# Hyena, feed-forward, attention and experts: the second batch's in-projection and the order of the first two turns

**Trace summary.** How to read it: one execution, slowest core, us unless ns; L and a number is a source line. 1 busy time by engine, 2 the same in 40 slices (tenths; PEclk the granted TensorE clock), 3 DMA queues, 4 the chain that set the end, 5 groups by cost and what they waited for, 6 DMA issues and landing times.

```text
span 648.8 us, 11062 instructions
## 1 busy us (share of the span) xinstructions
PE 547.0 (84%) x3658; PEld 405.9 (63%) x3658; DVE 436.8 (67%) x1380; ACT 250.7 (39%) x498; POOL 297.6 (46%) x360
## 2 busy tenths in 40 slices
PE   4646987999989998999989999968769799999773
PEld 2335766757856865865866775754524578887551
DVE  3867554847786886886797787654664765554495
ACT  2503403533543542552651553334234555553000
POOL 1152003203402762671672482483664466777393
PEclk9857988999999999999999999989879999999797
DMA  8999970000000020030020011010572665622892
GB/s 328 390 289 315 387 267 0 2 1 2 1 2 0 22 85 1 0 105 0 0 84 19 0 58 36 1 46 25 202 271 78 216 184 196 198 95 104 332 418 68
DMA packets 45143, 78.30 MB, mean 121 GB/s; under 512 B 3941, under 2 KB 35467, under 8 KB 44592
## 3 DMA queue, kind: packets, MB, share of 16 engines
q1 hardware_dynamic: 34848, 55.56, 25.3%
q0 software_dynamic: 7104, 16.98, 7.5%
q10 hardware_dynamic: 3152, 5.26, 2.3%
HBM read 37.09 MB, written 43.98 MB: 125 GB/s over the span
## 4 chain that ended last, share of the span: by engine, by line
PE 52%; DVE 20%; ACT 8%; issue 7%; POOL 7%; DMA 4%; DVEq 0%; POOLq 0%; ACTq 0%
PE ps L790 8%; PE ps L718 6%; PE ps L801 5%; ACT store_c L537 5%; PE ps L847 4%; PE ps L1017 3%; PE ps L859 3%; PE ps L991 3%; PE ps L975 2%; PE ps L741 2%; PE ps L763 2%; PE ps L817 2%; POOL xtok L1648 2%; PE ps L1041 2%; DMA out<-mix_lnE 1%
## 5 line engine op out<-in xcount | busy, mean ns | idle before, releaser
L1722 POOL DMA_INDIRECT xdisp<-send,slots x84 | 86.7, 1032 | 27.1 <-issue 27.1
L537 ACT ACTIVATE store_c<-ps 128x1024 f32<-128x1024 f32 x64 | 62.0, 1022 | 66.4 <-PE ps L847 66.4
L1733 POOL DMA_INDIRECT routed<-mix_gy,mix_where x64 | 62.8, 980 | 29.3 <-issue 24.2
L801 PE MATMUL ps<-w_sb,hT 128*128 128x256 f32 x256 | 62.2, 393 | 2.2 <-DVE hT L1256 2.2
L790 PE MATMUL ps<-x1hi,w13hi 128*128 128x256 f32 x256 | 60.9, 320 | 2.8 <-DVE hT L1256 2.6
L718 PE MATMUL ps<-xT,win 128*128 128x256 f32 (+1 forms) x192 | 51.9, 418 | 9.3 <-ACT uc L474 3.4
L801 PEld LDWEIGHTS ps<-w_sb,hT 128*128 128x128 f32 x256 | 48.0, 194 | 16.0 <-issue 7.2
L1655 POOL TENSOR_TENSOR rstdA<-mvA,ln_eps 128x2 f32<-128x2 f32 x8 | 1.5, 194 | 114.3 <-DVE mvA L1164 114.3
L790 PE MATMUL ps<-x1lo,w13hi 128*128 128x256 f32 x256 | 51.9, 284 | 0.0
L790 PE MATMUL ps<-x1hi,w13lo 128*128 128x256 f32 x256 | 51.8, 284 | 0.0
L718 PEld LDWEIGHTS ps<-xT,win 128*128 128x128 f32 x192 | 38.0, 206 | 20.5 <-ACT uc L474 6.2
(11 more groups left out here) (259 smaller groups left out, 1218.2 us busy)
## 6 DMA issues: line engine op xcount, KB each, us to landing
routed<-send SPq DMA_DIRECT2D x1, 12288.0 KB, 80.3
xdisp<-send SPq DMA_DIRECT2D x1, 8832.0 KB, 48.0
mix_gx<-xdisp SPq DMA_DIRECT2D x16, 552.0 KB, 4.1
mix_wex<-in_wexp SPq DMA_DIRECT2D x1, 6144.0 KB, 20.6
mix_wex<-routed SPq DMA_DIRECT2D x4, 1536.0 KB, 21.7
xtok<-in_x SPq DMA_DIRECT2D x1, 2048.0 KB, 18.4
w13raw<-in_w SPq DMA_DIRECT2D x2, 1024.0 KB, 21.1
out<-mix_lnE ACTq DMA_DIRECT2D x8, 256.0 KB, 3.1
```

Of the source, the lines that this page charges most:

```text
L537: nc.scalar.activation(prob[n % 2][:, 2 * p:2 * p + 2, :], ps[:, 3 + 2 * p:5 + 2 * p, :], ACT.Exp)\
L801: last = mm(halves(bank[1])[:, t, :], hT[:, h, t * P:(t + 1) * P], w2_sb[:, h, :], start=h == 0, stop=h == HT - 1)
L1722: Gp.indirect_dma_start(out=xdisp, out_offset=bass.IndirectOffsetOnAxis(ap=to[:, t, k:k + 1], axis=0), in_=row[:, t, :], in_offset=None, b ...
L1733: Gp.indirect_dma_start(out=routed, out_offset=bass.IndirectOffsetOnAxis(ap=where[:, j, i:i + 1], axis=0), in_=gy[:, j % YBUF, i, :], in_o ...
```

**Timings so far.**

| | before |
|---|---|
| median of 3 | 651.51 us |
| profiled execution | 651.19 us, its span 648.8 us, mean granted TensorE clock 0.952 |
| busy | PE 547.0 us (84%), VectorE 436.8, ScalarE 250.7, GpSimd 297.6 |
| first turn | 0 to about 54.5 us |
| second turn | about 54.5 to 101.6 us |
| one convolution operation (L1181) | 480 ns on average; a batch has 12 of this and the next form |
| one projection operation (L718) | 418 ns on average, x192 in the run |
| batch two's output projection (L763 x8) | 91.77 to 93.77 us |
| w2 arrives | 13.6 us after its issue at 3.05 us |

**Reference program.**

```python
u = x @ in_proj_w.T + in_proj_b                 # block 1 (A): 256 -> 768
uc = causal depthwise conv of width 3 over u    # + short_b
x0, x1, v = split(uc)
v = fftconv(v * x1, k, filter_bias)             # k: a small sine network times a decay
block1 = (v * x0) @ out_proj_w.T + out_proj_b
hidden = fwht(silu(x @ W1.T) * (x @ W3.T))      # block 2 (B): 256 -> 1024
block2 = hidden @ W2.T
block3 = rmsnorm(attention(x) @ Wo)             # block 3 (C)
block4 = shared(x) + top-6-of-64 experts(x)     # block 4 (R, then X)
```

**Patch.** The projection of the second batch (`N.u0` to `N.u2` on TensorE, `N.e*` on ScalarE, `N.c0`, `N.c1` on VectorE) moves from the second turn into the first, among the first batch's steps, in PSUM banks 3, 6 and 7; the first batch uses banks 0, 4 and 5. The matmuls of the filter network are issued in the middle of a projection. The lower halves of w1 and w3 are made in four pieces at other places, the three w2 stages become `F.8`, `F.10` and `F.11`, the first of them in the first turn, and the bias additions are split 4 and 12 instead of 2 and 14, the 12 behind the first batch's layer norm. The second turn has an order of its own, in which the first spectrum product is a step by itself (`A.Yr`). In the final stage a semaphore is merged into another, with no other effect. Turns three and later keep their order.

```diff
-        FIRST = """F.0 A.u0 F.1 A.c0 A.u1 F.2 A.c1 A.u2 F.3 A.c2 A.vT A.real F.6 F.4 F.5 A.imag A.mix F.7 A.back A.out
-                   A.ln1 A.ln2 A.tr F.8""".split()
-        SECOND = [step for at_turn in ORDER for step in (at_turn,) + (("F.9",) if at_turn == "B.up3" else ())]
+        FIRST = """F.0 F.1 A.u0 A.u1 F.2 A.c0 A.c1 A.u2 F.3 F.8 A.vT F.12 A.c2 A.real F.4 F.5 A.imag A.Yr F.6 N.u0 N.u1
+                   A.mix F.13 N.e0 N.c0 A.back N.e1 N.c1 F.14 A.out N.u2 A.ln1 F.15 A.ln2 F.7 A.tr N.e2""".split()
+        SECOND = """F.10 A.vT B.up0 A.real B.up1 A.imag F.11 B.up2 B.up3 F.9 A.Yr B.up4 B.up5 A.mix B.up6 B.up7 A.c2
+                    A.back B.down0 B.down1 A.out A.ln1 A.ln2 B.down2 B.down3 B.ln1 A.tr B.ln2 B.tr""".split()
...
-                    n = {"F": 0, "H": 0, "K": 0, "X": 0, "A": a, "B": b, "C": c, "R": r, "S": s, "T": r}[step[0]]
+                    n = {"F": 0, "N": 1, "H": 0, "K": 0, "X": 0, "A": a, "B": b, "C": c, "R": r, "S": s, "T": r}[step[0]]
...
+
+        def at_second(b):
+            return isinstance(b, int) and b == 1
+
+        def a_bank(b, k):
+
+            return bank[((0, 4, 5, 0), (3, 6, 7, 4))[b][k] if isinstance(b, int) and b < 2 else 0]
...
-                at(act, "a_full", b, part + 1, 9)
-                ago(act, "a_yx" if part == 2 else "a_vT", b, 1, 1)
+                at(act, "a_proj", b, part + 1, 3)
+                ago(act, "a_yx" if part == 2 else "a_Yi", b, 1, 1)
+                columns = halves(a_bank(b, part))
                 for q in range(2):
...
-                    nc.scalar.activation(u[:, m, 2:L + 2], halves(bank[0])[:, q, :], ACT.Identity,
+                    nc.scalar.activation(u[:, m, 2:L + 2], columns[:, q, :], ACT.Identity,
...
             steps["F.6"] = lambda _: w13_upper()
+            steps["F.12"] = lambda _: a_u(0, 2)
+            steps["A.u2"] = lambda b: None if at_first(b) else a_u(b, 2)
+            steps.update({f"N.e{k}": lambda b, k=k: a_u(b, k) for k in range(3)})
             steps["F.9"] = lambda _: w2_back()
...
-                        last = mm(view[:, 1, :], mat[wide], taps[:, 0, :], start=False, stop=True)
-                    last.then_inc(i_pe, 1)
+                        mm(view[:, 1, :], mat[wide], taps[:, 0, :], start=False, stop=True).then_inc(i_pe, 1)
...
             def hadamard():
 
                 pe.wait_ge(i_w2, 6)
+                at(pe, "a_u", 1, 3, 3)
+                at(pe, "a_vtok", 1, 1, 1)
                 for q in range(HT // 2):
...
-                pe.wait_ge(i_w13, 2)
+                pe.wait_ge(i_w13, 4)
...
             def a_u(b, part):
-                a_wait(b, part)
-                if at_first(b) and part == 0:
-                    pe.wait_ge(s_u, 32)
+                if at_first(b):
+                    if part == 0:
+                        pe.wait_ge(s_u, 32)
+                elif at_second(b):
+                    if part == 0:
+                        pe.wait_ge(s_xT, 16)
+                else:
+                    a_wait(b, part)
                 for q in range(2):
                     m = 4 - 2 * part + q
                     for c in range(DT):
-                        last = mm(halves(bank[0])[:, q, :], win[:, c, m * P:(m + 1) * P], xT0[:, c, toks(b)],
+                        last = mm(halves(a_bank(b, part))[:, q, :], win[:, c, m * P:(m + 1) * P], xT0[:, c, toks(b)],
                                   start=c == 0, stop=c == DT - 1)
-                last.then_inc(S["a_full"], 1)
+                    if at_first(b) and q == 0:
+                        f_pe(part + 1)
+                last.then_inc(S["a_proj"], 1)
...
             def a_vT(b):
-                a_wait(b, 3)
+                if at_first(b):
+                    at(pe, "a_u", 0, 1, 3)
+                elif at_second(b):
+                    at(pe, "a_u", 0, 2, 3)
+                else:
+                    a_wait(b, 3)
                 at(pe, "a_vT", b, 1, 1)
...
                 a_wait(b, 4 + k)
+                if at_second(b) and k == 0:
+                    at(pe, "a_x1T", 0, 1, 1)
...
-            def w13_rest(q):
+            def w13_rest(q, c):
                 dve.wait_ge(i_w13hi, q + 1)
-                V.tensor_tensor(w13lo[:, q, :, :], w13raw[:, q, :, :], w13hi[:, q, :, :].bitcast(F32), ALU.subtract)\
+                V.tensor_tensor(w13lo[:, q, c, :], w13raw[:, q, c, :], w13hi[:, q, c, :].bitcast(F32), ALU.subtract)\
                     .then_inc(i_w13, 1)
 
-            def w2_across():
-
-                dve.wait_ge(s_w2l, 16)
-                src, dst = w2_sb, w2_tmp
-                for n, step in enumerate((1, 2, 4)):
-                    s = src[:, :, :].rearrange("p (o two i) d -> p o two (i d)", two=2, i=step)
-                    d = dst[:, :, :].rearrange("p (o two i) d -> p o two (i d)", two=2, i=step)
-                    V.tensor_tensor(d[:, :, 0, :], s[:, :, 0, :], s[:, :, 1, :], ALU.add).then_inc(i_w2, 1)
-                    V.tensor_tensor(d[:, :, 1, :], s[:, :, 0, :], s[:, :, 1, :], ALU.subtract).then_inc(i_w2, 1)
-                    dve.wait_ge(i_w2, 2 * n + 2)
-                    src, dst = dst, src
+            def w13_both():
+                for c in range(DT):
+                    w13_rest(0, c)
+
+            def w2_across(n):
+
+                if n == 0:
+                    dve.wait_ge(s_w2l, 16)
+                else:
+                    dve.wait_ge(i_w2, 2 * n)
+                src, dst = (w2_sb, w2_tmp) if n % 2 == 0 else (w2_tmp, w2_sb)
+                step = 1 << n
+                s = src[:, :, :].rearrange("p (o two i) d -> p o two (i d)", two=2, i=step)
+                d = dst[:, :, :].rearrange("p (o two i) d -> p o two (i d)", two=2, i=step)
+                V.tensor_tensor(d[:, :, 0, :], s[:, :, 0, :], s[:, :, 1, :], ALU.add).then_inc(i_w2, 1)
+                V.tensor_tensor(d[:, :, 1, :], s[:, :, 0, :], s[:, :, 1, :], ALU.subtract).then_inc(i_w2, 1)
...
 
             def a_conv(b, part):
-                ch = chains["A"]
-                if part == 0:
-                    ch.begin(b)
                 at(dve, "a_u", b, part + 1, 3)
                 for q in range(2):
                     m = 4 - 2 * part + q
-                    ch.link(V.scalar_tensor_tensor(out=uc[:, m, :], in0=u[:, m, 1:L + 1], scalar=sw[:, 1, m:m + 1],
-                                                   in1=uc[:, m, :], op0=ALU.mult, op1=ALU.add))
-                ch.settle()
+                    last = V.scalar_tensor_tensor(out=uc[:, m, :], in0=u[:, m, 1:L + 1], scalar=sw[:, 1, m:m + 1],
+                                                  in1=uc[:, m, :], op0=ALU.mult, op1=ALU.add)
+                last.then_inc(S["a_conv"], 1)
+                at(dve, "a_conv", b, 2 * part + 1, 6)
                 for q in range(2):
                     m = 4 - 2 * part + q
-                    ins = V.scalar_tensor_tensor(out=uc[:, m, :], in0=u[:, m, 0:L], scalar=sw[:, 0, m:m + 1],
-                                                 in1=uc[:, m, :], op0=ALU.mult, op1=ALU.add)
-                    if q == 0:
-                        ch.link(ins)
-                ins.then_inc(S["a_conv"], 1)
+                    last = V.scalar_tensor_tensor(out=uc[:, m, :], in0=u[:, m, 0:L], scalar=sw[:, 0, m:m + 1],
+                                                  in1=uc[:, m, :], op0=ALU.mult, op1=ALU.add)
+                last.then_inc(S["a_conv"], 1)
                 if part == 1:
-                    ch.settle()
-                    at(dve, "a_conv", b, 2, 3)
+                    at(dve, "a_conv", b, 4, 6)
+                    ago(dve, "a_full", b, 1, 6)
                     V.tensor_tensor(vT[:, :, :], uc[:, 4:6, :], uc[:, 2:4, :], ALU.mult).then_inc(S["a_vT"], 1)
...
                 at(dve, "a_Vi", b, 1, 1)
-                ago(dve, "a_full", b, 7, 9)
+                ago(dve, "a_full", b, 4, 6)
+                chains["A"].begin(b)
...
-                     "A.c2": lambda b: a_conv(b, 2), "A.imag": a_Yr, "A.mix": a_Yi, "A.back": a_yx, "A.ln1": a_ln, "A.ln2": a_ln2,
+                     "A.c2": lambda b: a_conv(b, 2), "A.imag": lambda b: None if isinstance(b, int) and b < 2 else a_Yr(b), "A.Yr": a_Yr, "A.mix": a_Yi, "A.back": a_yx, "A.ln1": a_ln, "A.ln2": a_ln2,
...
-                if isinstance(b, int) and b < 2:
-                    dve.wait_ge(i_bout, b + 1)
+                at(dve, "a_full", b, 5, 6)
+                if isinstance(b, int) and b < 3:
+                    dve.wait_ge(i_bout, (1, 1, 2)[b])
...
-            steps.update({f"F.{6 + q}": lambda _, q=q: w13_rest(q) for q in range(2)})
+            steps.update({"F.13": lambda _: w13_both(), "F.14": lambda _: w13_rest(1, 0), "F.15": lambda _: w13_rest(1, 1)})
+            steps.update({f"N.c{k}": lambda b, k=k: a_conv(b, k) for k in range(2)})
...
-            steps["F.8"] = lambda _: w2_across()
+            steps.update({step: lambda _, n=n: w2_across(n) for n, step in enumerate(("F.8", "F.10", "F.11"))})
...
```

(56 more changed lines are left out.)

**Forecast.** No engine was taken as saturated up to 101.6 us; the path runs from engine to engine. Gaining 2 us in the first turn, 13 in all by turn three, carried through, gave 638.5 us, from 634.5 to 643.5.

**Effect.** Run time went down by 2.5%.

The kernel takes 636.42 us (median of 4, 633.47 to 638.73) against 651.77 us, a ratio of 0.9753 with a 95% interval of 0.9711 to 0.9795. The profiled execution took 637.25 us with a span of 635.3 us, 13.5 us less than the span before.

What follows compares the result with a forecast made beforehand.

Steps and rivals of the forecast that it cites:

- First turn, predicted to end near 52.3 us: First turn: a walk through the new order in place ends it near 52.3 us, 2 us gained.
- The reason given first: First turn: 12 bias additions on GpSimd go behind the first layer norm, whose power waited behind 14 taking 11.56 us.
- the other reason given: First turn: the filter's second layer starts after half a projection; no size of its own given.
- the walk through the order: Second turn: spectrum product right behind the Hadamard step begins near 62 us, inverse transform near 71.5, turn three near 87 to 89.
- dangers for the other side: Second turn: additions stretch VectorE's operations, TensorE stays at half clock, in-order queues stall; 13 us eaten, 653 us; slower 0.03.
- Turn three, predicted to start at 87 to 89 us: Start of turn three's projection on TensorE: 87 to 89 us in place of 101.6, so 13 us in all.
- The terms taken as separate: Second turn no longer holds three projections (3.37, then about 2 us each), two convolutions, their product and the first w2 stage.
- The gain carries through: Later turns: they keep their work and order, zeroing traffic is not waited for, so the 13 us should carry through.

**Why the prediction was right, and where its steps were off.**

The prediction was 638.5 us with 634.5 to 643.5; measured were 636.4. The direction, the size and the place (the second turn's chain, cut short ahead of turn three) were right. That the size came out so near is in part luck: turn three started later than forecast, and a faster clock, which the sum didn't hold, made up for it.

**Main cause.** The second turn was one chain through all engines, and the change shortens it in two ways that help each other. The second batch's projection and two convolutions run in the first turn; and the second turn has an order in which the spectrum product starts at 65.1 us in place of 79.4 and the inverse transform at 75.1 in place of 89.1, ahead of half the down projection. Turn three's first up-projection starts at 91.7 us in place of 105.2, which is the whole gain of 13.5 us. With the projection alone put back into the second turn it starts at 103.7; with the old order alone put back, at 101.4; with both, at 105.3. The first of these figures holds a loss that is not the projection's own: the 12 bias additions stood beside the convolutions and slowed them. With the projection put back and the additions ahead of the layer norm, as before the change, the up-projection starts at 99.1. So without the projection's move the rest of the change is worth 6.1 us, and the move 7.4 more. With the old order in place the move is worth only 3.9 (105.3 less 101.4).

**First turn, predicted to end near 52.3 us in place of 54.5.** VectorE's last operation of it began at 52.18 in place of 53.83 and ended at 52.88 in place of 54.52, so 1.6 us were gained where 2 were forecast. The reason given first is in the traces: the layer norm's power no longer waits for the bias additions. The chain of before runs through the 14 additions on GpSimd, from 38.97 us for 11.56, and the power started behind them at 50.49, 1.32 us after its input was there at 49.17. First three operations of before, then two of the kernel after:

```profile
28.36 2.29 DVE L1139 TENSOR_TENSOR w13lo<-w13raw,w13hi 128x2048 fp32r<-128x2048 f32 x1 [2.52 <-ACT w13hi L455]
49.02 0.15 DVE L1164 BATCH_NORM_AGGREGATE mvA<-statA 128x2 f32<-128x6 f32 x1
50.49 0.18 POOL L1655 TENSOR_TENSOR rstdA<-mvA,ln_eps 128x2 f32<-128x2 f32 x1
```

```profile
47.71 0.15 DVE L1198 BATCH_NORM_AGGREGATE mvA<-statA 128x2 f32<-128x6 f32 x1
47.94 1.08 POOL L1687 TENSOR_TENSOR rstdA<-mvA,ln_eps 128x2 f32<-128x2 f32 x1 [18.88 <-DVE mvA L1198]
```

The first spectrum product begins 1.30 us earlier (30.58 in place of 31.88), and the power's input is there 1.31 us earlier. The filter's earlier second layer, the other reason given, isn't what the chain shows there. In the kernel before, the chain runs through the subtraction of 2.29 us that makes w1's lower half and stood right ahead of the filter's last copies; the change moved that subtraction behind the spectrum products. How much of the 1.30 us each part gave was not tried. The wait of 1.32 us shrinks to 0.08. Against this, the power's first step takes 1.08 us in place of 0.18, beside a subtraction of w3's lower half on VectorE; that term the prediction did not have. With the 12 additions put back ahead of that norm in the changed kernel, the first turn ended 3.9 us later, and not by that wait: the additions were done at 49.0 us, when the power was wanted only at 51.8. They had doubled the convolutions beside them (0.88 to 1.8 us a pair). That cost of the other place is missing in the prediction too.

**Second turn, the walk through the order.** The spectrum product was predicted near 62 and the inverse transform near 71.5 us; they came at 65.1 and 75.1. Three pieces of the chain account for the first 3.1 us. The first up-projection, with the clock granted at 0.50 from 52.9 to 57 us, took 2.93 us where the next one took 1.45. The transform behind it took 1.53 us where one took 0.88 in the kernel with the old order. The last two of the four operations on w2, slowed by the bias additions beside them, took 3.45 us on the chain in place of 2.4. The prediction named both the slowing of VectorE by the additions and the low clock, but only as dangers for the other side, and put neither into its sum; they were real, and small against the gain.

**Turn three, predicted to start at 87 to 89 us in place of 101.6.** It started at 90.0: 11.6 us in place of 13. That was made up by a term that was missing: TensorE's clock. Before, the third batch's projection took 3.55 us, with the clock granted at 0.50 from 103 to 105 us; after, 1.73 us at 1.00. These 1.8 us aren't assured: TensorE idled 2.82 us ahead of the transposition before it in the kernel before and 2.83 us in the kernel after, and with the bias additions put back ahead of the first layer norm it idled 2.82 us too and the projection took 3.41 us. What sets the clock there stays open.

**The terms taken as separate.** The prediction counted off what left the second turn as if each piece had a price. With only the first w2 stage (two of its six operations) put back, turn three's up-projection came within 0.1 us of the changed kernel. The projection's move is worth 12.0 us with the bias additions where the change has them and 7.4 us with the additions placed as before. The total came out near because the prediction walked through the finished order, and because of the clock; its pieces don't add up to it.

**The gain carries through.** That was right: where the third batch leaves block 1 the difference is 13.5 us, and 13.6 where the eighth does. What was not foreseen is that the part behind it can take 6 to 7 us more by itself (below).

**What to carry to other kernels.**

When a change has a new order and early work that goes with it, undoing one at a time can make each seem to be nearly the whole gain, so test both and the pair. Look at what else runs in the place to which a piece returns: here the bias additions stood there and made the projection look worth 12.0 us in place of 7.4. Before placing slow GpSimd work in a gap, look at which VectorE operations run there: a product that reads one operand from PSUM kept its 0.68 us beside the additions, and pairs of convolutions that read two from SBUF went from 0.88 to 1.8 us. When comparing small changes of a long kernel, compare the time of a fixed point in the trace behind the change, as the total also carries what the clock does afterwards.

**What the runs showed of the hardware.**

**GpSimd's additions and VectorE's operations on two SBUF operands hold each other up.** A convolution operation takes 0.48 us alone and mostly 0.83 to 0.94 us beside the additions; an add or subtract operation on w2 1.22 and 1.62 to 1.84. GpSimd pays too. Its additions by themselves take 0.71 us, but one of before took 2.70 us and one of after 3.97; the latter is one of the first four, beside which VectorE ran the moved w2 stage (minimum, median, maximum in ns, from the view of the tile xtok of before and of after):

```profile
L1648 POOL TENSOR_TENSOR xtok<-xtok,send x16: 711/712/2702, 22.8 to 49.8; 128x256 f32<-128x256 f32 x16
```

```profile
L1680 POOL TENSOR_TENSOR xtok<-xtok,send x16: 716/726/3966, 22.9 to 60.8; 128x256 f32<-128x256 f32 x16
```

In the kernel before, VectorE had begun a 2.28 us subtraction of two SBUF operands at 38.81, just ahead of the additions at 38.97, and kept its usual length: there the one that started first kept going and the other waited. The Trainium skill's page "SBUF — State Buffer", section "Who interferes with whom", states that only the port pair shared by the two engines makes such contention, and as an exclusive lock; with VectorE's and GpSimd's lengths above, the trace agrees. The first step of a layer norm's power on GpSimd, an addition two columns wide, took 1.08 us beside such a VectorE operation in the changed kernel and 0.18 without one.

**6 to 7 us can be lost behind the eighth batch's block 1, where TensorE's clock falls.** Behind the point where the eighth batch leaves block 1 (399 us in the changed kernel) these kernels have the same instructions to do. Two windows, 60 to 70 us and 80 to 90 us behind that point, the changed kernel first, then that with only the first w2 stage put back (columns: window, its length, busy time of PE, PEld, DVE, ACT and POOL, granted clock, DMA share, GB/s):

```profile
459.08:469.08 10.00, 5.58 (x31) 2.66 (x29) 8.26 (x50) 3.41 (x6) 5.74 (x9) 0.84 0.91 347
479.08:489.08 10.00, 9.31 (x43) 5.38 (x40) 5.54 (x10) 3.73 (x7) 2.40 (x3) 1.00 0.32 98
```

```profile
459.25:469.25 10.00, 9.03 (x24) 4.42 (x23) 9.30 (x57) 2.27 (x4) 5.43 (x9) 0.50 1.03 394
479.25:489.25 10.00, 10.00 (x39) 4.06 (x38) 3.25 (x5) 3.00 (x4) 4.00 (x5) 0.61 0.26 76
```

The clock is granted at 0.50 and 0.61 in place of 0.84 and 1.00. The experts' first transposition comes 95.7 us behind the point in place of 89.7, and their results are read back 195.6 us behind it in place of 189.5. The first window alone doesn't decide it: with the bias additions ahead of the layer norm the clock was 0.56 there too, but 1.00 from 80 to 90 us, and the part behind the point was only 0.8 us longer (237.0 in place of 236.2). That the low clock is what costs the 6 us fits these rows and was not tested by itself. Of 26 executions of the kernel before beside the experiments, three took 658 to 659 us with a mean clock of 0.937 to 0.940, where most had 0.946 to 0.952. The Trainium skill's page "TensorE: Matmul & The Clock Gate", section "What's actually happening", says that the number of matmuls at the lower level at the start differs from run to run of one kernel; the mean clocks just given differ from run to run as well, over the whole kernel. What tips a kernel into the slower pattern was not tried and stays open.
